# Turning and projecting two 500-node steps of a graph-attention layer together, each product on 64 rows of the TensorE array

**Profiler page.** One profiled execution on the slowest core, in us unless ns is written; L12 is line 12 of the kernel. 1 busy time (PEld: TensorE's weight loads), 2 busy tenths in 40 slices (PEclk: granted clock), 3 DMA queues, 4 the chain that ended last, 5 costly groups with the idle time before them and its releaser, 6 DMA issues.

```text
span 4892.4 us, 115577 instructions
## 1 busy us (share of the span) xinstructions
PE 4761.1 (97%) x46992; PEld 2314.9 (47%) x46992; DVE 3217.7 (66%) x10272; ACT 4409.7 (90%) x4689; POOL 944.2 (19%) x929
## 2 busy tenths in 40 slices
PE   6999999999999999999999999999999999999998
PEld 2444444444444444444444444444444444444443
DVE  5666666666666666666666666666666666666661
ACT  0789999899989999999998999998999999999998
POOL 4122112211222112211211112111211122112110
PEclk9999999999999999999999999999999999999999
DMA  5232423242332423233322242232522234223210
GB/s 125 71 99 67 93 59 100 72 90 70 88 78 71 98 69 88 71 81 82 98 64 76 70 107 73 68 80 71 116 73 65 66 99 95 64 59 96 71 41 3
DMA packets 192989, 382.25 MB, mean 78 GB/s; under 512 B 97352, under 2 KB 140360, under 8 KB 192456
## 3 DMA queue, kind: packets, MB, share of 16 engines
q1 hardware_dynamic: 190404, 365.82, 30.5%
q10 hardware_dynamic: 2052, 9.04, 0.8%
HBM read 349.62 MB, written 24.58 MB: 76 GB/s over the span
## 4 chain that ended last, share of the span: by engine, by line
PE 88%; DVE 5%; DMA 3%; issue 1%; ACT 1%; SPq 1%; POOL 0%; ACTq 0%; DVEq 0%; POOLq 0%
PE sums_ps L701 24%; PE tile L681 22%; PE tile L670 20%; PE row L651 19%; DVE unread L508 2%; DMA diag<-shift_parts_sb 2%; SPq L261 1%; PE row L628 1%; PE row L636 1%; ACT tile L441 1%; DMA adj_in<-in_adj 1%; PE row L713 1%; PE row L619 1%; ACT probs L449 0%; DVE shift_rest L535 0%
## 5 line engine op out<-in xcount | busy, mean ns | idle before, releaser
L508 DVE CUSTOM_DVE_ANT_0 unread<-row,pen 125x500 bf16<-125x500 f32 x4608 | 2926.2, 675 | 1369.9 <-PE row L651 1346.9
L441 ACT ACTIVATE tile<-tile 125x1000 f32<-125x1000 f32 x2304 | 2178.1, 987 | 333.1 <-PE tile L670 273.0
L449 ACT ACTIVATE probs<-tile 125x1000 f32<-125x1000 f32 x2304 | 2219.4, 1003 | 133.3 <-PE tile L681 29.4
L681 PEld LDWEIGHTS tile<-diag,pen 128*128 128x128 bf16 x18432 | 1127.8, 98 | 758.4 <-ACT tile L441 449.0
L681 PE MATMUL tile<-diag,pen 128*128 128x125 bf16 x18432 | 1425.8, 219 | 26.4 <-DMA diag<-shift_parts_sb 23.5
L701 PE MATMUL sums_ps<-probs,v_sb 125*32 125x250 f32 x18432 | 1450.1, 386 | 0.7 <-ACT probs L449 0.7
L651 PE MATMUL row<-k_sb,q_sb 128*128 128x500 bf16 x4608 | 1352.3, 378 | 32.1 <-DMA k_sb<-qk_parts 16.8
L670 PE MATMUL tile<-q_sb,k_sb 128*128 128x500 bf16 x4608 | 1360.0, 377 | 18.2 <-ACT probs L449 17.5
L355 POOL TENSOR_SCALAR pen<-adj_in 125x1500 bf16<-125x1500 f32 x384 | 553.9, 1442 | 2896.7 <-PE tile L681 2150.6
L670 PEld LDWEIGHTS tile<-q_sb,k_sb 128*128 128x128 bf16 x4608 | 358.3, 98 | 717.3 <-ACT probs L449 362.3
L701 PEld LDWEIGHTS sums_ps<-probs,v_sb 125*32 125x32 f32 x18432 | 363.1, 108 | 597.6 <-issue 459.4
(11 more groups left out here) (54 smaller groups left out, 690.3 us busy)
## 6 DMA issues: line engine op xcount, KB each, us to landing
adj_in<-in_adj SPq DMA_DIRECT2D x374, 656.2 KB
adj_in<-in_adj SPq DMA_DIRECT2D x374, 76.2 KB
k_sb<-qk_parts SPq DMA_DIRECT2D x240, 93.8 KB, 5.0
q_sb<-qk_parts SPq DMA_DIRECT2D x96, 187.5 KB, 3.4
qk_parts<-parts SPq DMA_DIRECT2D x126, 125.0 KB
adj_in<-in_adj ACTq DMA_DIRECT2D x10, 656.2 KB
q_sb<-qk_parts SPq DMA_DIRECT2D x48, 125.0 KB, 3.9
x_in<-in_x SPq DMA_DIRECT2D x48, 125.0 KB
```

The source lines that it names most:

```text
L441: act.activation(tile_ps[t % 2][0:ROWS, :, 0:SPAN], tile_ps[t % 2][0:ROWS, :, 0:SPAN], ACT.Prelu, scale=1.0 / SLOPE, alpha=SLOPE).then_inc ...
L449: act.activation(probs[0:ROWS, quad % 2, 2 * half:2 * half + 2, :], tile_ps[t % 2][0:ROWS, :, 0:SPAN], ACT.Exp, scale=SLOPE / ATT ** 0.5). ...
L508: dve.tensor_tensor_reduce(out=unread[:, n % RING, :], in0=row_ps[n % RING][0:ROWS, 0:SPAN], in1=pen[0:ROWS, chunk % 2, r, g * SPAN:(g + 1 ...
L681: last = pe.matmul(tile_ps[half][:, e, r * ROWS:(r + 1) * ROWS], pen[:, chunk % 2, r, t * ROWS:t * ROWS + WIDE], diag[:, chunk % 2, r, 2 * ...
```

**Starting point.**

| what | value |
|---|---|
| time, median of 3 runs (lowest to highest) | 4893.46 us (4889.33 to 4894.47) |
| profiled execution, its own time | 4894.22 us |
| span of the profiled execution | 4892.4 us, granted TensorE clock 0.999 |
| PE busy | 4761.1 us, 97% |
| ACT busy | 4409.7 us, 90% |
| DVE busy | 3217.7 us, 66% |
| POOL busy | 944.2 us, 19% |
| ACT, leaky scores L441, mean of one | 987 ns |
| ACT, exponentials L449, mean of one | 1003 ns |
| DVE, row maximum L508, mean of one | 675 ns, and 83 ns for its read-out |
| DVE, first part of a Q product L484, mean of one | 678 ns |

**Computes.**

```python
feats   = einsum('bnf,hfo->bhno', h, kernel)               # values, "V"
f_self  = einsum('bnf,hfd->hbnd', h, attention_kernel)     # queries
f_other = einsum('bnf,hfd->hbdn', h, attention_kernel_2)   # keys
scores  = einsum('hbnd,hbdm->hbnm', f_self, f_other)
masked  = a * scores
masked  = where(masked >= 0, masked, 0.2 * masked) / sqrt(16)
masked  = masked + where(a == 0, -1e9, 0)
attn    = softmax(masked) * where(a == 0, 0, 1)            # a: adjacency, 3000 x 3000 per graph
node    = relu(einsum('bhnm,bhmo->bhno', attn, feats) + bias)
out     = layernorm(x + node)                              # over the 64 features
```

**Patch.** For graphs 1 to 7 the two steps of a chunk are loaded side by side in x_prep, so that one set of four turns gives xT of 128 rows: features of the first step in rows 0 to 63, of the second in rows 64 to 127. The weights are loaded a second time into rows 64 to 127. The Q products of the two steps are then issued one after the other, each on its own 64 rows of the array (tile_position), to two banks of the ring; the V products alternate between the two in the same way. X, Q and V are each visited once in a chunk, at the end of tiles 2, 6 and 10. Buffers of the parts and the rest are doubled. In chunks with steps the rows of the next chunk are dealt out to the tiles by STEP_ROWS, and in tile 7 they all stand behind the first mask. The first graph's own preparation keeps its form, on rows 0 to 63.

```diff
+STEP_ROWS = (2,) + (4, 4, 4, 5, 4, 4, 2) + (5, 4, 4, 5, 4) * 2 + (5, 4, 4, 5, 5) + (0,)
...
-        w_qk = sb("w_qk", [F, 2 * HEADS * ATT])
-        w_v = sb("w_v", [F, HEADS * OUT])
+
+        w_qk = sb("w_qk", [2 * F, 2 * HEADS * ATT])
+        w_v = sb("w_v", [2 * F, HEADS * OUT])
...
-        x_prep = sb("x_prep", [ROWS, 2, BLOCKS, F])
-        xT = sb("xT", [F, SPAN])
-        parts = sb("parts", [128, 3, SPAN], bf16)
-        rest = sb("rest", [128, SPAN])
+        x_prep = sb("x_prep", [ROWS, 2, BLOCKS, 2, F])
+        xT = sb("xT", [2 * F, SPAN])
+        parts = sb("parts", [128, 2, 3, SPAN], bf16)
+        rest = sb("rest", [128, 2, SPAN])
...
-        VISITS = {"X": (2, 10), "Q": (5, 13), "V": (7, 17)}
-        ROW_START = [sum(NEXT_ROWS[:t]) for t in range(TILES + 1)]
+        VISITS = {"X": 2, "Q": 6, "V": 10}
 
         def steps_in(chunk):
             b, c = divmod(chunk, CHUNKS)
             return [(b + 1, 2 * c), (b + 1, 2 * c + 1)] if b + 1 < B and 2 * c < STEPS else []
 
         def rows_in(chunk, t):
-            return range(ROW_START[t], ROW_START[t + 1]) if chunk + 1 < ALL_CHUNKS else range(0)
+            if chunk + 1 == ALL_CHUNKS:
+                return range(0)
+            counts = STEP_ROWS if steps_in(chunk) else NEXT_ROWS
+            return range(sum(counts[:t]), sum(counts[:t + 1]))
...
-                    for n, (b, s) in enumerate(steps_in(chunk)):
-                        for kind in "XQV":
-                            if t == VISITS[kind][n]:
+                    if steps_in(chunk) and t == VISITS["X"]:
+                        yield "X", chunk // CHUNKS + 1, chunk % CHUNKS
+                    for b, s in steps_in(chunk):
+                        for kind in "QV":
+                            if t == VISITS[kind]:
                                 yield kind, b, s
...
-                k = b * STEPS + s
-                if k >= STEPS + 2:
-                    sp.wait_ge(row_filled, SLOT["X", (k - 2) // STEPS, (k - 2) % STEPS] + 1)
-                sp.dma_start(x_prep[:, k % 2, :, :],
-                             x_rows[k * SPAN:(k + 1) * SPAN, :].rearrange("(t p) f -> p t f", p=ROWS)
-                             ).then_inc(x_prep_loaded[k % 2], 16)
+                pair, j = divmod((b - 1) * STEPS + s, 2)
+                if pair >= 2:
+                    sp.wait_ge(row_filled, SLOT["X", (pair - 2) // 3 + 1, (pair - 2) % 3] + 1)
+                sp.dma_start(x_prep[:, pair % 2, :, j, :],
+                             x_rows[(b * STEPS + s) * SPAN:(b * STEPS + s + 1) * SPAN, :]
+                             .rearrange("(t p) f -> p t f", p=ROWS)).then_inc(x_prep_loaded[pair % 2], 16)
...
             def visit_parts(b, s):
                 n, k = SLOT["Q", b, s], b * STEPS + s
                 dve.wait_ge(row_filled, n + 1)
                 here = parts_of(b, s)
                 if b >= 1:
-                    dve.wait_ge(parts_stored, k * 48)
+                    dve.wait_ge(parts_stored[k % 2], k // 2 * 48)
                 dve.tensor_copy(here[:, 0, :], row_ps[n % RING][:, 0:SPAN]).then_inc(prep_first, 1)
                 dve.wait_ge(prep_first, k + 1)
-                if k >= 1:
-                    dve.wait_ge(prep_third, k)
-                dve.tensor_tensor(rest[:, :], row_ps[n % RING][:, 0:SPAN], here[:, 0, :], ALU.subtract
+                if k >= 2:
+                    dve.wait_ge(prep_third, k - 1)
+                dve.tensor_tensor(rest[:, s % 2, :], row_ps[n % RING][:, 0:SPAN], here[:, 0, :], ALU.subtract
                                   ).then_inc(row_emptied, 1)
...
-                n, k = SLOT["X", b, s], b * STEPS + s
+
+                n = SLOT["X", b, s]
                 if b == 0:
                     alone(pe, x_first_loaded[s], 16)
                 else:
-                    alone(pe, x_prep_loaded[k % 2], (k // 2 + 1 - STEPS // 2) * 16)
+                    pair = (b - 1) * 3 + s
+                    alone(pe, x_prep_loaded[pair % 2], (pair // 2 + 1) * 32)
                 if n >= RING:
                     alone(pe, row_emptied, n - RING + 1)
                 for t in range(BLOCKS):
-                    last = pe.transpose(row_ps[n % RING][0:F, t * ROWS:(t + 1) * ROWS],
-                                        x_first[:, BLOCKS * s + t, :] if b == 0 else x_prep[:, k % 2, t, :],
-                                        ident[0:ROWS, 0:ROWS])
+                    cols = slice(t * ROWS, (t + 1) * ROWS)
+                    if b == 0:
+                        last = pe.transpose(row_ps[n % RING][0:F, cols], x_first[:, BLOCKS * s + t, :],
+                                            ident[0:ROWS, 0:ROWS])
+                    else:
+                        last = pe.transpose(row_ps[n % RING][:, cols],
+                                            x_prep[:, pair % 2, t, :, :].rearrange("p j f -> p (j f)"),
+                                            ident[0:ROWS, 0:ROWS])
                 last.then_inc(row_filled, 1)
 
-            def visit_parts(b, s):
-                n, k = SLOT["Q", b, s], b * STEPS + s
+            def first_parts(s):
+                n = SLOT["Q", 0, s]
                 ring_free(n)
-                pe.wait_ge(row_emptied, SLOT["X", b, s] + 1)
-                pe.matmul(row_ps[n % RING][:, 0:SPAN], w_qk[:, :],
-                          xT_first[:, s * SPAN:(s + 1) * SPAN] if b == 0 else xT[:, :],
+                pe.wait_ge(row_emptied, SLOT["X", 0, s] + 1)
+                pe.matmul(row_ps[n % RING][:, 0:SPAN], w_qk[0:F, :], xT_first[:, s * SPAN:(s + 1) * SPAN],
                           start=True, stop=True).then_inc(row_filled, 1)
 
-            def visit_values(b, s):
-                n, k = SLOT["V", b, s], b * STEPS + s
+            def first_values(s):
+                n = SLOT["V", 0, s]
                 ring_free(n)
                 for t in range(BLOCKS):
-                    last = pe.matmul(row_ps[n % RING][0:ROWS, t * 64:(t + 1) * 64],
-                                     xT_first[:, (BLOCKS * s + t) * ROWS:(BLOCKS * s + t + 1) * ROWS] if b == 0
-                                     else xT[:, t * ROWS:(t + 1) * ROWS], w_v[:, :], start=True, stop=True)
+                    first = (BLOCKS * s + t) * ROWS
+                    last = pe.matmul(row_ps[n % RING][0:ROWS, t * 64:(t + 1) * 64], xT_first[:, first:first + ROWS],
+                                     w_v[0:F, :], start=True, stop=True)
                 last.then_inc(row_filled, 1)
+
+
+            def both_parts(b, pair):
+                n = SLOT["Q", b, 2 * pair]
+                ring_free(n + 1)
+                pe.wait_ge(row_emptied, SLOT["X", b, pair] + 1)
+                for j in range(2):
+                    pe.matmul(row_ps[(n + j) % RING][:, 0:SPAN], w_qk[j * F:(j + 1) * F, :], xT[j * F:(j + 1) * F, :],
+                              start=True, stop=True, tile_position=(j * F, 0)).then_inc(row_filled, 1)
+
+            def both_values(b, pair):
+                n = SLOT["V", b, 2 * pair]
+                ring_free(n + 1)
+                for t in range(BLOCKS):
+                    for j in range(2):
+                        last = pe.matmul(row_ps[(n + j) % RING][0:ROWS, t * 64:(t + 1) * 64],
+                                         xT[j * F:(j + 1) * F, t * ROWS:(t + 1) * ROWS], w_v[j * F:(j + 1) * F, :],
+                                         start=True, stop=True, tile_position=(j * F, 0))
+                        if t == BLOCKS - 1:
+                            last.then_inc(row_filled, 1)
...
-                    for i in rows[0:2] if t > 0 else []:
+                    shared = len(steps_in(chunk)) > 0 and t == VISITS["Q"] + 1
+                    for i in rows[0:2] if t > 0 and not shared else []:
                         row_score(chunk + 1, i)
                     if t == TILES - 1 and chunk + 1 < ALL_CHUNKS:
                         turn_maxima(chunk + 1)
...
-                    for i in rows[2:] if t > 0 else rows:
+                    for i in rows[2:] if t > 0 and not shared else rows:
...
-                    for n, step in enumerate(steps_in(chunk)):
-                        if t == VISITS["X"][n]:
-                            visit_nodes(*step)
-                        if t == VISITS["Q"][n]:
-                            visit_parts(*step)
-                        if t == VISITS["V"][n]:
-                            visit_values(*step)
+                    if steps_in(chunk):
+                        pair = chunk // CHUNKS + 1, chunk % CHUNKS
+                        if t == VISITS["X"]:
+                            visit_nodes(*pair)
+                        if t == VISITS["Q"]:
+                            both_parts(*pair)
+                        if t == VISITS["V"]:
+                            both_values(*pair)
```

More of the change, by code:

```diff
@@ L100, in gat_kernel @@
         const_loaded = sem("const_loaded")
+        low_loaded = sem("low_loaded")
         bias_loaded = sem("bias_loaded")
@@ L110, in gat_kernel @@
```

(53 more changed lines are left out.)

**After the run.** New time over old: 0.9902, so faster.

The changed kernel takes 4843.65 us (median of 5 runs, 4839.92 to 4846.89), the kernel before in the same comparison 4891.63 us. The ratio is 0.9902, 95% interval 0.9889 to 0.9916: 48.0 us faster. The profiled execution took 4846.89 us, its span is 4845.1 us at a granted clock of 0.998.

What follows compares the result with a forecast made beforehand. The prediction took TensorE to bound the kernel. Savings per pair of 0.36 (turns), 0.8 (Q) and 0.5 us (V), less 0.3 us of waits, net 1.36 us, 29 us for 21 pairs: 4865 us, range 4843 to 4890 us.

Steps and rivals of the forecast that it cites:

- TensorE sets the time: Chain of work: TensorE runs without a gap, busy 97% of the span; Q, V and X visits cost 2.48 us a step.
- The ceiling of 52 us: Whole kernel: the change would take away 52 us were the second step of each of the 21 pairs free.
- Turns, 0.36 us saved: Turns of X: one set falls away, 0.44 us, less about 0.08 us for dearer turns; 0.36 us saved a pair.
- Q, 0.8 us saved of 1.03: Q products: two row halves overlap, though not fully, as each product has two passes; 0.8 us saved a pair.
- V, 0.5 us saved of 1.01: V products: 0.126 us a record looks like weight loading, which may not overlap; 0.5 us saved a pair.
- Waits, 0.3 us lost: Tile 7: TensorE waits at its first mask for leaky scores, and for two free banks; 0.3 us lost a pair.
- The other side: Q and V halves run in line, only turns saved, tiles 6 and 7 wait 0.6 us a pair; about 4898 us.

**Why the prediction was right, and which of its sizes were not.**

**The main cause.** The change made the kernel 48.0 us faster because the products of two steps, standing on different 64-row halves of the array, run at the same time on the engine that sets the end. Two Q products (queries and keys) take 1.04 us where one took 1.03, and eight V products (values) 1.02 us where four took 1.01. With the same visits and banks but each product on all 128 rows the kernel took 4874.2 us, with both on the same half 4877.0 us, and with the halves 4843.65 us: some 31 us of the gain are the overlap, about 15 for Q and 15 for V. (The kernel with Q alone on all rows took 4859.4 us.) The kernel before took 4891.6 us beside the changed kernel and 4889.4 beside the others, so 31 us and the 15.2 us of the next paragraph fall some 2 us short of 48.0. The Trainium skill, page "TensorE: Matmul & The Clock Gate", section "Part 3: Packing small matmuls — row/col tiling", says that products in different row groups of the array overlap. These runs agree: 1.88 us in line and 1.04 us side by side.

**The rest of the gain** needs no overlap: 15.2 us stayed with products on all 128 rows. By the chain of work, one set of turns falls away in each pair (0.88 to 0.47 us, 0.41 us saved, 8.6 us for 21 pairs), and one visit of two products in line on all rows costs 1.78 us, against 2.06 and 2.02 us for two visits of 64 rows (0.52 us, 10.9 us for 21 pairs). Less the 0.19 us of the wait in tile 7 that makes 15.5 us. No run separates the turns from the visits. Of the 0.52 us, 0.32 are saved with both products on the same half too, where the two visits took 1.87 and 1.89 us.

**TensorE sets the time, and a visit of X (turns), Q or V costs what it takes there: right.** The chain of work ran through TensorE's groups without a gap before. The terms read from it, 2.24 us a pair after the wait in tile 7, give 47.0 us for 21 pairs; 48.0 us were measured, and a chunk with steps shrank from 101.5 to 99.3 us while one without stayed at 96.5.

**The ceiling of 52 us, the second step of each pair free: nearly reached.** The forecast took 29 us of these 52, and that was too little. 4865 us was forecast and 4843.65 measured. The direction and the mechanism were right, but that the time lies in the range of 4843 to 4890 us is luck: it does so by 0.65 us, where the five runs spread from 4839.92 to 4846.89.

- *Turns, 0.36 us saved: 0.41.* A set of four turns for both steps was taken as 0.08 us dearer than one for a single step; in the chain it took 0.58 for 0.55 us. The 0.08 us came from turns busy for 176 ns each, which were taken to have 128 weight columns but have 125, and 128 moving ones; the shared turns are busy for 162 ns each (13.6 us for 84).
- *Q, 0.8 us saved of 1.03: 1.02.* Some was held back because each fp32 product has two passes. The records show that both first passes start at 753.9 us and both second passes at 754.4.
- *V, 0.5 us saved of 1.01: 1.00.* This is the term most wrong. A V product has 64 columns and takes 0.126 us a record, which looked like weight loading that might not overlap. Whatever fills those 0.126 us overlaps as a whole: 16 records take 1.02 us. But here the order counts. With the four products of one half issued ahead of the four of the other the visit took 1.50 us and the kernel 4852.2 us: the second half started 0.49 us behind the first.
- *Waits, 0.3 us lost: 0.19.* The kind was right: with no rows ahead of its first mask, tile 7, the one behind the Q visit, waits for ScalarE's leaky scores (a piece of 1.00 us in the chain), and takes 3.69 us where its work is 3.50. A wait for two free banks does not show.

Together these turn 1.36 us a pair into 2.24.

**The other side did not come.** It was that the halves run one after the other, which was put at about 4898 us. Both ways of putting them in line measured 4874 and 4877 us, faster than before: even without overlap the shared turns and the fewer visits pay for the wait in tile 7. That case had been given 0.6 us of waits a pair, where the chain shows 0.19, and nothing for the products in line, which in one visit took 1.87 to 1.89 us for 2.06 and 2.02 in two.

**The new dealing of the rows is a part of the gain that the prediction did not weigh.** It saw only its cost, the wait in tile 7. With the score rows of the next chunk dealt out to the tiles as before the change the kernel took 4860.5 us: VectorE needs 0.67 and 0.69 us for the first Q product before its bank is free, and the next rows' second waits for it, 15.5 us in 21 waits. The new dealing trades a loss of 0.86 us a pair in tile 7 for one of 0.19.

**What to carry to other kernels.**

Where TensorE sets the time and a product is only 64 rows deep, look for a second, independent one, lay its operands on the other 64 partitions, alternate the two in program order and give each its own bank: here the second cost 0.01 us, for long streams (500 columns) and for short ones (64 columns) alike. One shared turn put the data on both halves at 0.03 us. Then look at who empties the banks: two full at once hold up whatever uses the ring next, and moving that work a little later kept about 17 us of the gain.

**What the runs showed of the hardware that was not expected.**

- Records of 64 columns, which take 0.126 us each on one half, overlap as fully as those of 500: 16 in 1.02 us. The weight load of one half does not hold up the other's: the first two, 180 and 182 ns long, both start at 770.6 us.
- TensorE starts a product on the free half ahead of products for the busy half that were issued before it. With the V products issued in two blocks of four, the fifth product starts 0.49 us behind the first, when three of the first block's eight records have yet to start, and the visit takes 1.50 us, between 1.02 us alternating and 1.89 us on one half. The Trainium skill, page "TensorE: Matmul & The Clock Gate", section "The mechanism", has matmuls start and end in program order, with only weight loads pulled ahead. By that order the second half could not have started before the first block's last record, at 0.81 us, and the visit would have taken about 1.8 us, an estimate from these start times. The measurement decides; what sets the 0.49 us stays open.
- The bf16 tile scores took 0.53 to 0.54 us in the chain behind products on 64 rows or on 32-column strips and 0.42 to 0.43 us behind fp32 products on 128 rows, turns on 125 rows and the bf16 score rows. So about 0.1 us goes with a change of shape between neighbours. Which part of the shape costs it was not tested, and over the whole kernel it is too little to see: the two kernels that differ by it in two places of each pair took 4877.0 and 4874.2 us.
- The Trainium skill, page "TensorEngine Tiling (Array Packing)", section "Gotcha 1: PSUM Pressure", says that different row tiles cannot use the same bank at once. All runs here used two banks, so none shows it.
